# Unread bf16 products on TensorE at waits, and the weight centring spread over three tiles

### What does this kernel compute?

```python
x = x + L0_xattn(ctx, layernorm(x), mask, ...)   # att0: 16 heads, softmax over 77 keys
x = x + L0_ffn(layernorm(x), ...)                # ffn0: ternary weights, depthwise convolution
x = x + L1_xattn(layernorm(x), ctx, ...)         # att1: layernorm of each head's q and k
#   q = _layernorm((x1 @ Wq.T).reshape(heads), ln_g, ln_b) * SCALE ; k likewise from Wk
x = x + L1_ffn(layernorm(x), ...)                # qkv, samp (attention across samples, gate), moe
x = x + L2_xattn(layernorm(x), ctx, ...)         # att2: with relative bias
x = x + L2_ffn(layernorm(x), ...)                # gates, and the spline part of the tail
x = x + L3_xattn(layernorm(x), ctx, ...)         # tail
x = x + L3_ffn(layernorm(x), ...)                # tail
```

### What does the change do?

It adds calls of `clocked` to TensorE's program: in att1 ahead of the first key and query transposes, in each attention behind the first two score tiles, in ffn0 ahead of and behind the last output products, at the ends of qkv and samp, and in the tail behind the parameter products. And it parts `centered` into the centring of wk1 (tile 4), that of wq1 (tile 6) and the gains (tile 8).

```diff
--- before.py
+++ after.py
@@ -428,14 +428,15 @@
                                           ALU.subtract, ALU.mult)
                 ins.then_inc(route["z_kept"], 1)
 
-            def centered():
+            def centered(name, wsum):
 
                 v.wait_ge(in_ffn, 48)
-                for name, wsum in zip(("wk1", "wq1"), a_wsum):
-                    w3 = w[name].rearrange("p (g d) -> p g d", d=DH)
-                    ch.link(v.tensor_reduce(wsum, w3, AX.X, ALU.add))
-                    ch.link(v.tensor_scalar(wsum, wsum, 1.0 / DH, None, ALU.mult))
-                    v.tensor_tensor(w3, w3, wsum.unsqueeze(2).broadcast_to([P, C * H, DH]), ALU.subtract).then_inc(s["w_centered"], 1)
+                w3 = w[name].rearrange("p (g d) -> p g d", d=DH)
+                ch.link(v.tensor_reduce(wsum, w3, AX.X, ALU.add))
+                ch.link(v.tensor_scalar(wsum, wsum, 1.0 / DH, None, ALU.mult))
+                v.tensor_tensor(w3, w3, wsum.unsqueeze(2).broadcast_to([P, C * H, DH]), ALU.subtract).then_inc(s["w_centered"], 1)
+
+            def gains():
                 ch.inc(v.tensor_scalar(a_gpar, a_par, w["g1"], None, ALU.mult))
                 ch.inc(v.tensor_scalar(a_bpar, a_par, w["b1"], None, ALU.mult))
                 ch.inc(v.tensor_scalar(a_gq[:, 0:1], w["g1"], 8.0 / DH, None, ALU.mult))
@@ -511,8 +512,12 @@
                     scores(u + 2)
                 if u >= 1:
                     residual(u - 1)
-                if lay == 0 and u == 5:
-                    centered()
+                if lay == 0 and u == 4:
+                    centered("wk1", a_wsum[0])
+                if lay == 0 and u == 6:
+                    centered("wq1", a_wsum[1])
+                if lay == 0 and u == 8:
+                    gains()
                 if lay == 2 and u in (12, 13):
                     last_weights_dve(v, ch, u - 12)
                 j = i + AHEAD[lay] + 1
@@ -901,9 +906,13 @@
                 out_biases_spread()
             if lay == 1:
                 for kind, j in (("kt", 0), ("qt", 0), ("z", 2), ("q", 2)):
+                    if kind in ("kt", "qt"):
+                        clocked(pe, take(kind, j), 5)
                     extra(kind, j)
             scores(0)
+            clocked(pe, take("kt", 1) if lay == 1 else take("p", 0, 0), 8)
             scores(1)
+            clocked(pe, take("kt", 1) if lay == 1 else take("p", 0, 0), 10)
             if lay == 1:
                 extra("kt", 1)
                 extra("qt", 1)
@@ -1282,7 +1291,9 @@
                     hidden(i + 1, 2)
                     hidden(i + 1, 3)
             row2(B - 1)
+            clocked(pe, 0, 16)
             outputs(B - 1)
+            clocked(pe, 0, 14)
 
 
 
@@ -1491,6 +1502,7 @@
 
             transposes(0, 0)
             qkv_samples(pe, body)
+            clocked(pe, 0, 12)
 
 
         UNITS = T * B
@@ -1888,6 +1900,7 @@
                     values_summed(it)
                 if it + 2 in ON_PE:
                     products_summed(it + 2)
+            clocked(pe, 0, 44)
             pe.sem_inc(moe["xT_psum"], 1)
 
 
```

### What did one profiled run look like?

How to read it: one execution, slowest core, us unless ns; L and a number is a source line. 1 busy time by engine, 2 the same in 40 slices (tenths; PEclk the granted TensorE clock), 3 DMA queues, 4 the chain that set the end, 5 groups by cost and what they waited for, 6 DMA issues and landing times.

```text
span 1351.7 us, 20740 instructions
## 1 busy us (share of the span) xinstructions
PE 1124.3 (83%) x7405; PEld 945.0 (70%) x7405; DVE 765.7 (57%) x1719; ACT 418.7 (31%) x869; POOL 497.9 (37%) x453
## 2 busy tenths in 40 slices
PE   6889698886588869899974999999993699876896
PEld 4778576674367755598864999999973577763564
DVE  3667767665467654788871222222239587638583
ACT  2445432222255631111111222222231244440365
POOL 4434511336446502276856111001325344310242
PEclk9789899999689989799986999999996699987798
DMA  7999000000100020000034432211212000000001
GB/s 281 386 387 386 3 0 1 21 1 0 75 1 1 1 88 1 1 1 9 32 115 176 161 115 80 98 39 49 83 47 59 1 1 1 1 1 1 0 24 40
DMA packets 43733, 93.59 MB, mean 69 GB/s; under 512 B 3822, under 2 KB 17807, under 8 KB 40839
## 3 DMA queue, kind: packets, MB, share of 16 engines
q1 hardware_dynamic: 35254, 62.24, 12.8%
q0 software_dynamic: 7104, 29.14, 6.0%
q10 hardware_dynamic: 1296, 1.18, 0.3%
HBM read 39.02 MB, written 51.51 MB: 67 GB/s over the span
## 4 chain that ended last, share of the span: by engine, by line
PE 69%; DVE 16%; issue 5%; ACT 5%; POOL 4%; DMA 1%; POOLq 0%; SPq 0%; DVEq 0%; ACTq 0%
PE PS L1949 10%; PE PS L1959 9%; PE PS L870 8%; PE PS L1832 4%; PE PS L1217 4%; PE PS L853 3%; PE PS L883 3%; PE PS L1486 3%; PE PS L843 3%; PE PS L825 2%; PE PS L1821 2%; PE PS L738 2%; PE PS L822 1%; PE PS L1858 1%; PE PS L1207 1%
## 5 line engine op out<-in xcount | busy, mean ns | idle before, releaser
L1949 PEld LDWEIGHTS PS<-scr 128*128 128x128 f32 x992 | 119.4, 196 | 5.2 <-issue 1.8
L1949 PE MATMUL PS<-scr 128*128 128x128 f32 x992 | 121.4, 280 | 1.5 <-issue 1.4
L588 POOL TENSOR_TENSOR scr<-scr,big 128x1232 f32<-128x1232 f32 x32 | 72.0, 2249 | 131.1 <-DVE big L396 131.1
L1982 ACT ACTIVATE scr<-PS,W 128x128 f32<-128x128 f32 x148 | 53.5, 367 | 193.6 <-PE PS L1949 193.6
L1959 PE MATMUL PS<-scr 128*128 128x256 f32 x496 | 112.2, 379 | 0.0
L691 ACT ACTIVATE big<-PS 128x512 f32<-128x512 f32 x144 | 74.5, 525 | 94.2 <-PE PS L853 94.0
L853 PE MATMUL PS<-W,scr 128*128 128x128 f32 x480 | 83.2, 297 | 21.4 <-ACT scr L686 8.1
L2012 DVE TENSOR_SCALAR scr<-PS,W 128x128 f32<-128x128 f32 x148 | 51.4, 350 | 86.5 <-PE PS L1949 86.4
L1959 PEld LDWEIGHTS PS<-scr 128*128 128x128 f32 x496 | 91.8, 190 | 11.2
L870 PEld LDWEIGHTS PS<-scr,big 128*128 128x128 f32 x640 | 85.3, 200 | 7.4 <-issue 5.7
L870 PE MATMUL PS<-scr,big 128*128 128x34 f32 (+1 forms) x640 | 87.5, 279 | 0.0
(11 more groups left out here) (407 smaller groups left out, 2430.1 us busy)
## 6 DMA issues: line engine op xcount, KB each, us to landing
expert_in<-zeros SPq DMA_DIRECT2D x1, 19712.0 KB, 55.2
expert_out<-zeros SPq DMA_DIRECT2D x1, 19712.0 KB, 106.6
scr<-ew_in POOLq DMA_DIRECT2D x12, 1024.0 KB, 6.6
scr<-expert_in SPq DMA_DIRECT2D x38, 128.0 KB, 2.1
big<-ew_in POOLq DMA_DIRECT2D x4, 1024.0 KB, 8.9
expert_out<-scr POOLq DMA_DIRECT2D x28, 128.0 KB, 2.0
W<-pack SPq DMA_DIRECT2D x1, 2458.0 KB, 8.8
W<-pack SPq DMA_DIRECT2D x1, 2152.0 KB, 8.4
```

Source lines behind the costliest of these rows:

```text
L588: g.tensor_tensor(sc3, sc3, a_mx[u % 3].unsqueeze(2).broadcast_to([P, H, S2]), ALU.subtract).then_inc(s["sub_ready"], 1)
L1949: ins = pe.matmul(bank(1 + f % 4, G), e_w1[slot][:, k, f * P:(f + 1) * P], e_xT[:, k, :], start=(k == 0), stop=(k == C - 1))
L1982: a.activation(e_h[:, f, :], bank(1 + f % 4, G), ACT.Relu, bias=moe_bias(e, f)).then_inc(s["h_act"], 1)
```

### How fast was the old version?

| what | value |
|---|---|
| time, median of 3 | 1347.45 us |
| profiled execution, its own time | 1353.44 us |
| span of its records | 1351.7 us |
| mean granted clock of TensorE | 0.904 |
| TensorE busy | 1124.3 us (83%) |
| VectorE busy | 765.7 us (57%) |
| GpSimd busy | 497.9 us (37%) |
| ScalarE busy | 418.7 us (31%) |
| chain of waits: TensorE, VectorE | 69%, 16% |

### Faster or slower?

Slower: a run takes 0.65% more time than it did.

The changed kernel takes 1359.55 us (median of 12 runs, 1355.17 to 1363.86); the kernel before, over 12 runs, 1350.42 us (1343.01 to 1358.71). The ratio is 1.0065 with a 95% interval of 1.0043 to 1.0086: slower by 0.65%, some 9 us, where 15 us less were forecast.

The account below looks back on a forecast made before the run. The prediction took TensorE's pace at the half clock after waits to set the time where the change acts. Its terms, 3 + 3 + 2.5 + 3 + 3.5 + 1 - 1 = 15 us less, gave 1332 us, 8 times in 10 between 1321 and 1343.

Parts of the forecast that it names:

- most of the centring, spread over three tiles, goes into slack: First attention: the VectorE centring block, parted over three tiles, mostly disappears into slack, for 3.5 us less.
- The reading of the block's own price: First attention: two score additions start 11.35 us apart across the centring block, where some 6.5 are usual.
- The opening of the first attention: First attention's start: roughly 10 us of half-clock TensorE work becomes 5 to 6 if the clock holds; 3 us counted.
- The second attention: Second attention: TensorE work runs faster behind unread products, 3 us less, 1.7 of it from eight query products alone.
- The third attention: Third attention: unread products keep TensorE's clock up, 2.5 us less.
- The tail: Tail: eight transposes that took 1.97 us and the products behind them run faster, 3 us less.
- The stage ends: Barriers: about 1 us either way after ternary, up to 2 lost after projection, 1 gained at the experts; summed +1 - 1.
- The other side, 1352 us: Strongest contrary case: unread products run at half clock (0.43 us each) and delay real work, 1352 us; slower given 0.04.
- The terms of the unread products: All forecast gains and losses except the centring's: three attentions, tail and stage ends, 11.5 us together.

### Why was the prediction wrong?

The main cause: the centring was put at tiles 4, 6 and 8 of the first attention. There almost nothing of it is hidden: its three parts make TensorE wait 3.48, 3.48 and 3.07 us, 10.0 us in all, and each wait is followed by a stretch of 11 to 12 us at a mean granted clock of 0.58 to 0.66, which cost another 13.8 us. The six tiles across it took 66.2 us in the changed kernel's trace and 49.1 us before the change: 17.1 us lost. With the centring put back as one block the kernel took 1342.17 us and the six tiles 49.1 us. With the split alone and no new unread products it took 1369.88 us. So the unread products alone gain 0.71% (interval of the ratio 0.9890 to 0.9967), the split alone loses 1.00% (1.0058 to 1.0141), and together the kernel is 0.65% slower (1.0043 to 1.0086). The two add up to a loss of 0.29%; the rest of the difference lies within the intervals.

How the six tiles add up: where nothing disturbs them, additions are 6.32 and 7.73 us apart in turn, so six tiles take some 42.1 us (an estimate from the tiles around). The block of before had 2.53 us of wait and one stretch at the lower clock: 49.1. The changed kernel had 10.0 us of waits and three such stretches: 66.2. With the three waits filled it had the first and not the second: 52.4.

Point by point:

- **That most of the centring, spread over three tiles, goes into slack, for 3.5 us,** is the step that failed. It took for granted that a tile hides a third of the block, and that the thirds are as short alone. Neither held at even tiles. First, an even tile hides 0.1 us of extra VectorE work (3.61 us of it made TensorE wait 3.48 us), where an odd one, at which the block of before stood, hides 2.0 us (4.52 us gave a wait of 2.53). Second, at the even tiles GpSimd has the subtraction and the bias addition to do back to back, 2.25 + 1.26 us, and VectorE's parts start with them: a scaling of 128 x 32 elements took 1.17 us, as the first one in the block did, where alone it takes 0.18, and a subtraction of 128 x 512 elements 1.70 and not 0.69. The three parts took 10.4 us of VectorE's time (3.6, 3.6 and 3.2), where the block took 4.5. The Trainium skill, "SBUF — State Buffer", section "SBUF: two separate sides", says that VectorE and GpSimd share one pair of ports as an exclusive lock: an instruction of VectorE in a two-port mode, or with two inputs in SBUF beside one of GpSimd that reads SBUF, contends for it, and whichever starts first holds it for its whole instruction. The trace agrees: the scaling started at 73.30 and ended at 74.47, and GpSimd's instruction, begun before it, ended at 74.43.
- **The reading of the block's own price** was off too: the forecast held 11.35 us against 6.5 that are usual. The pair of tiles across the block usually takes 7.7 us, so the excess there was 3.6 us, and another 3.3 us stood in the pair behind it (9.63 and not 6.32 us), at the lower clock. That is 6.9 us, of which 3.5 us were forecast to come back.
- **It left out what a wait does to the clock**, though it counted on the clock everywhere else. Behind the waits of 3.48, 3.48 and 3.07 us the stretches ran at a granted clock of 0.66, 0.58 and 0.66. With twelve unread products in each of the three waits the clock was 1.00 over the whole 53 us, the six tiles took 52.4 us and not 66.2, and the kernel took 1344.99 us. The Trainium skill, "TensorE: Matmul & The Clock Gate", section "HAM oscillation — how this bites in real kernels", tells of the same figure in another kernel, where a wait in each tile of a loop makes the next tile start at the lower clock, every time; the three stretches here agree.
- **The idea of the split was right at another place.** With the same three parts at tiles 5, 7 and 9, TensorE waited 0.62 us behind each weight, the clock was 1.00, the six tiles took 44.2 us, 4.9 us less than before the change (forecast 3.5), and the kernel took 1340.10 us, ratio 0.9864. The 4.9 us are of one execution; in the kernel's time the difference to the unread products with the block left alone (2.1 us between medians) isn't clear of the noise.
- **The opening of the first attention, forecast 3 us**: 4.4 us in the changed kernel's trace, by luck. In the traces of three other kernels with the same products there the clock fell to 0.50 by 45 us all the same, and from the first score tile to the fourth it took 18.1 to 18.2 us, as before (18.4), where the changed kernel's trace has 14.3. In three of the four profiled executions this term is next to nothing.
- **The second attention, forecast 3 us**: 4.7 us in the changed kernel's trace, mis-sized low. The difference to before falls from 13.2 us at its first layernorm to 8.5 at its third score tile. The part that was named, 1.7 us from eight query products, came: they took 3.75 us before and 1.97 us after. It isn't safe either: with the unread products alone the same attention fell to a clock of 0.50 behind its second tile and took some 3 us longer than before.
- **The third attention, forecast 2.5 us**: 4.3 us, with these products in all four traces. But in the trace without any new unread product it was 2.8 us shorter than before as well, so between 1.5 and 4.3 us are theirs.
- **The tail, forecast 3 us**: 0.8 us at its start, 0.4 us over the whole of it. From the start of the eight transposes to the first statistics it was 6.5 us and is 5.7; the products behind the transposes fell back to 1.15 us a pair. Another 2.6 us came at the end of the third attention and in the gates (the difference falls from 4.8 to 2.2 us), where the change has put nothing: the stretch at the lower clock was shorter in this execution, and in the trace of the split alone it was too.
- **The stage ends, forecast 0 together** (1 us lost behind ternary and projection, 1 gained at the experts): some 2 us lost. At the end of ternary the difference grew by 1.0 us, from 12.2 to 13.2 (in the three other traces with these products it fell by 0.5). Behind the projection VectorE waited 1.59 us at the barrier for TensorE, and from the second attention to the first sample tile the difference grew from 8.5 to 10.3 us. In the samples and at the experts together 0.9 us came back, of them 0.27 us in the experts' first products (6.44 us, not 6.71); the 44 products (11.77 us) fitted into the wait, behind which TensorE idled another 5.5 us.
- **The other side, 1352 us**, was named by another way: that the products themselves run at half clock and hold work back. With the unread products alone the kernel was faster than before, so that is not what made the change a loss.

The terms of the unread products came to 11.5 us in the forecast, and alone they measured some 10 us (4 to 15), so their sum was near while the single terms moved both ways: that is in part luck. Without the failed step the forecast would have stood close: the products and the split at odd tiles together took 13.1 us less than the kernel before in the same session (1353.24 - 1340.10), and 18 us less by the ratio.

### What carries over to other kernels?

Work that is moved out of a block costs what it costs at its new place: look in the timeline at what the neighbour engines do there, and at how long the engine that waits for it has nothing else to do. Here three waits of 3 us cost 10 us in themselves and 13.8 us more through the clock, so a wait that can't be avoided is better had once than three times, or filled with unread products. When two changes with gains and losses go in together, time each alone: here one gave 0.7% and the other took 1.0%. And a term that hangs on the clock is read from more than one profiled execution: the same instructions gave 4.4 us in one and nothing in three.

### What did the runs show of the hardware that had not been expected?

- Tiny instructions of VectorE can be held for most of a GpSimd instruction: 128 x 2 elements took 1.86 us beside one and ended with it (118.88 and 118.86 us in the changed kernel's trace), 0.22 us without. The reduction beside it (L435, 0.68 us) was not stretched in any of the traces.
- Twelve unread bf16 products of 128 x 512 (2.75 us) in a wait of about 3.5 us were enough to keep the granted clock at 1.00 through three waits. Eight and ten of them in the opening were enough in one profiled execution and not in three others, with the same instructions; part of the spread between runs of one kernel (1335.77 to 1352.63 us with the unread products alone) may come from this, which was not tested.
